# GNN layer on eight cores: edge and class bytes shared differently between ScalarE and VectorE, masks made in two operations, x and adjacency loaded further ahead

### Which function is being tuned?

```python
h = relu(layernorm(x))                                # x: 8192 x 256
e = leaky_relu(h @ a[:256] + (h @ a[256:]).T, 0.2)    # 8192 x 8192
U = softmax(where(adj > 0, e, -9e15), axis=1)         # adj: 8192 x 8192, 0 or 1
prop = 0.5 * U @ h
rowsum = sum(U * 0.5 * U, axis=1)
coe = sigmoid(temp)
xi = h * rowsum[:, None]
feat = coe[2] * (prop - xi) + (1 - coe[2]) * (h + prop - xi)
feat = sign(feat) * max(|feat| - 1e-6, 0)
pu = U @ feat
odd = coe[0] * (feat - coe[3] * pu) + (1 - coe[0]) * h0
even = pu + (feat - coe[3] * pu) * rowsum[:, None]
out = x + coe[1] * even + (1 - coe[1]) * odd
```

### What was edited?

- Start: all eight groups of x have a place of their own and are loaded without waits, then four adjacency halves, and six more behind the first f1 row; there are six buffers in place of five, and ScalarE makes the first edge halves early. The inverse root is seeded by a power on GpSimd in place of a square root on ScalarE; the sum of h is made by GpSimd, with one small matmul, in place of eight matmuls of 512 columns. The first values come in two groups of four tiles.
- Chunks: edge and class bytes carry one bit; VectorE makes mask 1 as class AND edge, and mask 2 as edge XOR mask 1, each in one operation with two tensors, with no code in between. In the other blocks ScalarE makes one of the four class tiles; in own blocks it makes five of the eight, and VectorE makes the second edge half of each chunk.
- Packing takes three operations in place of one.
- The last chunk of a block is multiplied half by half, and ScalarE takes the sums of the first half while the second runs.

```diff
-ADJ_SLOTS = 5
+ADJ_SLOTS = 6
...
+CLASS_SCALE = 2.0 ** 100
+MASK_BYTE = 8.0
+MASK_BITS = 0x08080808
+HOP1_M, HOP2_M = 2.0 ** 11, 2.0 ** 10
+ACT_K, ACT_K_B = 1, 5
...
+def by_vector(i):
+
+    return i >= 2 * NCH2 and i % 2 == 1
+
+
+def act_share(c):
+
+    jts = chunk(c)[4]
+    return range(jts - (ACT_K if c < NCH2 else ACT_K_B), jts)
...
             def load_half(i):
                 if i >= ADJ_SLOTS:
-                    sp.wait_ge(S["edge_done"], i - ADJ_SLOTS + 1)
+                    if by_vector(i - ADJ_SLOTS):
+                        sp.wait_ge(S["v_edge_done"], vector_edges(i - ADJ_SLOTS + 1))
+                    else:
+                        sp.wait_ge(S["edge_done"], act_edges(i - ADJ_SLOTS + 1))
                 sp.dma_start(adjb[:, i % ADJ_SLOTS, :], adj[i // 2, :, i % 2 * (CH // 2):(i % 2 + 1) * (CH // 2)])\
                     .then_inc(adj_in[i % ADJ_SLOTS], 16)
 
             def load_adj(c):
                 for i in (2 * c, 2 * c + 1):
-                    if i >= ADJ_SLOTS:
+                    if i >= EARLY:
                         load_half(i)
...
+            for g in range(2, NXG):
+                load_x(g)
             sp.dma_start(sig, temp.partition_broadcast(P)).then_inc(S["temp_in"], 16)
-            for i in range(ADJ_SLOTS):
+            for i in range(4):
                 load_half(i)
-            for g in range(X_SLOTS, NXG):
-                sp.wait_ge(S["tr_done"], pairs_to(XG * (g - X_SLOTS + 1)))
-                sp.wait_ge(S["vdots_done"], dots_to(XG * (g - X_SLOTS + 1)))
-                sp.wait_ge(S["own_done"], g - X_SLOTS + 1)
-                load_x(g)
-                if g == X_SLOTS:
-                    sp.wait_ge(S["f1_sb"], 1)
-                    sp.dma_start(f1_dram[0:IT], f1t[0:IT]).then_inc(S["f1_out"], 16)
-                    sp.wait_ge(S["f1_out"], 16)
-                    load_f1row(0)
+            sp.wait_ge(S["f1_sb"], 1)
+            sp.dma_start(f1_dram[0:IT], f1t[0:IT]).then_inc(S["f1_out"], 16)
+            sp.wait_ge(S["f1_out"], 16)
+            load_f1row(0)
+            for i in range(4, EARLY):
+                load_half(i)
...
+            def class_edge(c):
+                b, g, it, rows, jts = chunk(c)
+                if c == 0:
+                    act.wait_ge(S["f_first"], 3)
+                if c == 2:
+                    act.wait_ge(S["q_done"], 2)
+                if g == 0:
+                    act.wait_ge(f1row_in[b % 2], 16 * (b // 2 + 1))
                 if c >= 2:
-                    act.wait_ge(S["code_done"], c - 1)
-                for i in (2 * c, 2 * c + 1):
-                    act.wait_ge(adj_in[i % ADJ_SLOTS], 16 * (i // ADJ_SLOTS + 1))
-                    act.activation(edge[:, c % 2, i % 2 * (CH // 2):(i % 2 + 1) * (CH // 2)].bitcast(F8),
-                                   adjb[:, i % ADJ_SLOTS, :], ACT.Sigmoid, bias=step_bias, scale=STEP_SCALE,
-                                   saturate=False).then_inc(S["edge_done"], 1)
-
-            deviations(0)
+                    act.wait_ge(S["mask_done"], 2 * (c - 1))
+                for k in act_share(c):
+                    j = first_tile(c) + k
+                    act.activation(cmp[:, c % 2, k * rows:(k + 1) * rows], f1row[:, b % 2, 0:rows],
+                                   ACT.Relu, bias=big[:, j:j + 1], scale=CLASS_SCALE)\
+                        .then_inc(S["act_cmp_done"], 1)
+
+            def edge_half(i):
+                c = i // 2
+                act.wait_ge(adj_in[i % ADJ_SLOTS], 16 * (i // ADJ_SLOTS + 1))
+                act.activation(edge[:, c % 2, i % 2 * (CH // 2):(i % 2 + 1) * (CH // 2)],
+                               adjb[:, i % ADJ_SLOTS, :], ACT.Relu, scale=CLASS_SCALE).then_inc(S["edge_done"], 1)
+
...
+                if g == 3:
+                    edge_half(0)
+                if g == 5:
+                    edge_half(1)
...
+            def take_sums(b, half):
...
                 if c >= 2:
-                    step_edge(c)
+                    act.wait_ge(S["mask_done"], 2 * (c - 1))
+                    edge_half(2 * c)
+                    if c == block_end(b_out) + 1:
+                        take_sums(b_out, 1)
+                    if not by_vector(2 * c + 1):
+                        edge_half(2 * c + 1)
+                if 2 <= c + 1 < NCH1:
+                    class_edge(c + 1)
+                if c == block_end(b_out):
+                    take_sums(b_out, 0)
 
...
                 if i == 0:
-                    dve.wait_ge(S["sd_done"], g + 1)
-                    dve.reciprocal(rstd[:, ts], rstd[:, ts]).then_inc(chain, 1)
+                    dve.wait_ge(S["seed_done"], g + 1)
+                    dve.tensor_tensor(ytmp[:, ts], rstd[:, ts], rstd[:, ts], ALU.mult).then_inc(chain, 1)
...
+            def compare(c, ks):
+                b, g, it, rows, jts = chunk(c)
+                for k in ks:
+                    if k in act_share(c):
+                        continue
+                    if g == 0 and k == 0:
+                        dve.wait_ge(f1row_in[b % 2], 16 * (b // 2 + 1))
+                    j = first_tile(c) + k
+                    dve.tensor_scalar(cmp[:, c % 2, k * rows:(k + 1) * rows], f1row[:, b % 2, 0:rows], thr[:, j:j + 1],
+                                      MASK_BYTE, ALU.is_gt, ALU.mult).then_inc(S["cmp_done"], 1)
+
+            def edge_rest(c):
+
+                i = 2 * c + 1
+                dve.wait_ge(adj_in[i % ADJ_SLOTS], 16 * (i // ADJ_SLOTS + 1))
+                dve.tensor_scalar(edge[:, c % 2, CH // 2:], adjb[:, i % ADJ_SLOTS, :], 0.0, MASK_BYTE, ALU.is_gt,
+                                  ALU.mult).then_inc(S["v_edge_done"], 1)
+
+            def mask1(c):
+                dve.wait_ge(S["cmp_done"], compares(c + 1))
+                dve.wait_ge(S["act_cmp_done"], act_compares(c + 1))
+                dve.wait_ge(S["edge_done"], act_edges(2 * (c + 1)))
+                if c >= NCH2:
+                    dve.wait_ge(S["v_edge_done"], vector_edges(2 * (c + 1)))
+                if c >= 2:
+                    dve.wait_ge(S["mm_done"], c - 1)
+                dve.scalar_tensor_tensor(m1[:, c % 2, :].bitcast(U32), cmp[:, c % 2, :].bitcast(U32), MASK_BITS,
+                                         edge[:, c % 2, :].bitcast(U32), ALU.bitwise_and, ALU.bitwise_and)\
+                    .then_inc(S["mask_done"], 1)
+
+            def mask2(c):
+                dve.wait_ge(S["mask_done"], 2 * c + 1)
+                dve.scalar_tensor_tensor(m2[:, c % 2, :].bitcast(U32), edge[:, c % 2, :].bitcast(U32), MASK_BITS,
+                                         m1[:, c % 2, :].bitcast(U32), ALU.bitwise_and, ALU.bitwise_xor)\
+                    .then_inc(S["mask_done"], 1)
...
-            def compare(c):
-                b, g, it, rows, jts = chunk(c)
-                if g == 0:
-                    dve.wait_ge(f1row_in[b % 2], 16 * (b // 2 + 1))
-                for k in range(jts):
-                    j = first_tile(c) + k
-                    dve.tensor_scalar(cmp[:, c % 2, k * rows:(k + 1) * rows], f1row[:, b % 2, 0:rows], thr[:, j:j + 1],
-                                      CMP_BASE, ALU.is_gt, ALU.add).then_inc(S["cmp_done"], 1)
-
-            def encode(c):
-                dve.wait_ge(S["cmp_done"], compares(c + 1))
-                dve.wait_ge(S["edge_done"], 2 * (c + 1))
-                dve.tensor_tensor(code[:, c % 2, :].bitcast(U32), edge[:, c % 2, :].bitcast(U32),
-                                  cmp[:, c % 2, :].bitcast(U32), ALU.bitwise_and).then_inc(S["code_done"], 1)
-
-            def masks(c):
-                dve.wait_ge(S["code_done"], c + 1)
-                if c >= 2:
-                    dve.wait_ge(S["mm_done"], c - 1)
-                src = code[:, c % 2, :].bitcast(U32)
-                dve.tensor_scalar(m1[:, c % 2, :].bitcast(U32), src, M1_BITS, None, ALU.bitwise_and)\
-                    .then_inc(S["mask_done"], 1)
-                dve.tensor_scalar(m2[:, c % 2, :].bitcast(U32), src, M2_BITS, None, ALU.bitwise_and)\
-                    .then_inc(S["mask_done"], 1)
...
             def pack(c, n):
                 if n >= PK_SLOTS:
                     dve.wait_ge(pk_out[n % PK_SLOTS], 16 * (n // PK_SLOTS))
-                tiles_a, tiles_b = (code[:, c % 2, :].bitcast(U32).rearrange("p (b i x) -> p b i x", b=2, i=2)[:, :, i, :]
-                                    for i in range(2))
-                dve.scalar_tensor_tensor(pk[:, n % PK_SLOTS, :, :], tiles_b, 2, tiles_a, ALU.logical_shift_left,
-                                         ALU.bitwise_or).then_inc(S["pack_done"], 1)
+                dve.wait_ge(S["mask_done"], 2 * c + 2)
+                m1a, m1b, m2a, m2b = (m[:, c % 2, :].bitcast(U32).rearrange("p (b i x) -> p b i x", b=2, i=2)[:, :, i, :]
+                                      for m in (m1, m2) for i in range(2))
+                to = pk[:, n % PK_SLOTS, :, :]
```

(126 more changed lines are left out.)

202 lines of the change are left out of this document (91 added, 111 removed).

### What does the profiler show before the change?

One profiled execution on the slowest core, in us unless ns is written; L12 is line 12 of the kernel. 1 busy time (PEld: TensorE's weight loads), 2 busy tenths in 40 slices (PEclk: granted clock), 3 DMA queues, 4 the chain that ended last, 5 costly groups with the idle time before them and its releaser, 6 DMA issues.

```text
span 1083.8 us, 31194 instructions; the slowest of 8 cores (1071.5 to 1083.8 us)
## 1 busy us (share of the span) xinstructions
PE 838.8 (77%) x12551; PEld 809.0 (75%) x12551; DVE 972.8 (90%) x1741; ACT 609.5 (56%) x471; POOL 503.1 (46%) x600
## 2 busy tenths in 40 slices
PE   2894776756774766687778887979889989999886
PEld 2673776756764766686778887979889989999776
DVE  6666999989998999999999999999999989984756
ACT  3668788755765666667555565746555565620001
POOL 0000000486058106701563848486775657485755
PEclk9965889987997998698989999999999999999999
DMA  9704999999999999999997999899999989831121
GB/s 284 237 14 130 332 339 345 332 322 339 343 323 343 325 344 315 347 332 337 316 331 214 338 307 347 299 322 334 320 319 269 351 265 335 291 147 47 46 84 50
DMA packets 50629, 298.53 MB, mean 275 GB/s; under 512 B 5878, under 2 KB 9014, under 8 KB 16822
## 3 DMA queue, kind: packets, MB, share of 16 engines
q1 hardware_dynamic: 50486, 296.54, 82.8%
HBM read 289.41 MB, written 7.11 MB: 274 GB/s over the span
## 4 chain that ended last, share of the span: by engine, by line
DVE 35%; DMA 27%; PE 14%; issue 10%; ACT 7%; POOL 4%; SPq 1%; DVEq 0%; POOLq 0%; ACTq 0%
DMA adjb<-adj 25%; DVE cmp L714 18%; DVE code L720 7%; ACT edge L443 5%; DVE m L730 5%; PE acc L860 3%; PE acc L862 3%; PE acc L882 2%; PE acc L880 2%; DMA w<-x 2%; PE acc L819 1%; ACT w L453 1%; DVE sums L697 1%; DVE sums L687 1%; PE acc L826 1%
## 5 line engine op out<-in xcount | busy, mean ns | idle before, releaser
L880 PE MATMUL acc<-w,m 128*128 128x132 f16 x4096 | 537.9, 229 | 198.0 <-DVE m L730 186.6
L443 ACT ACTIVATE edge<-adjb,small 128x2048 fp8e4<-128x2048 f32 x256 | 505.8, 2001 | 264.2 <-DMA adjb<-adj 217.4
L880 PEld LDWEIGHTS acc<-w,m 128*128 128x128 fp8e4 x4096 | 424.4, 104 | 211.4 <-issue 211.1
L882 PE MATMUL acc<-w,m 128*128 128x132 f16 x4096 | 538.2, 232 | 0.2 <-issue 0.2
L714 DVE TENSOR_SCALAR cmp<-f1row,nodes 128x512 uint8<-128x512 f32 (+1 forms) x768 | 477.8, 688 | 0.0
L882 PEld LDWEIGHTS acc<-w,m 128*128 128x128 fp8e4 x4096 | 413.9, 101 | 3.4 <-issue 3.4
L720 DVE TENSOR_TENSOR code<-edge,cmp 128x1024 uint32<-128x1024 uint32 x128 | 168.4, 1316 | 19.5 <-ACT edge L443 18.9
L961 POOL TENSOR_TENSOR sums<-sums,low 128x528 f32<-128x528 f32 (+1 forms) x12 | 33.2, 2770 | 312.0 <-ACT low L513 311.6
L860 PE MATMUL acc<-w,m 128*128 128x128 f16 x1360 | 156.7, 219 | 0.0
L862 PE MATMUL acc<-w,m 128*128 128x128 f16 x1360 | 156.7, 219 | 0.0
L860 PEld LDWEIGHTS acc<-w,m 128*128 128x128 fp8e4 x1360 | 133.2, 98 | 0.0
(11 more groups left out here) (143 smaller groups left out, 807.9 us busy)
## 6 DMA issues: line engine op xcount, KB each, us to landing
adjb<-adj SPq DMA_DIRECT2D x256, 1024.0 KB, 13.5
w<-x SPq DMA_DIRECT2D x7, 1024.0 KB, 8.7
mask_scratch<-pk SPq DMA_DIRECT2D x23, 256.0 KB, 15.7
pk<-mask_scratch SPq DMA_DIRECT2D x23, 256.0 KB, 2.9
f1row<-f_scratch SPq DMA_DIRECT2D x4, 512.0 KB, 8.8
f1row<-f_scratch SPq DMA_DIRECT2D x8, 256.0 KB, 9.5
w<-x SPq DMA_DIRECT2D x2, 512.0 KB, 4.7
xh<-x_own SPq DMA_DIRECT2D x8, 128.0 KB, 8.5
```

Of the source, the lines that this page charges most:

```text
L443: act.activation(edge[:, c % 2, i % 2 * (CH // 2):(i % 2 + 1) * (CH // 2)].bitcast(F8), adjb[:, i % ADJ_SLOTS, :], ACT.Sigmoid, bias=step_ ...
L880: pe.matmul(acc[:, i, 0:2 * W], m1[:, c % 2, cs].bitcast(F8), w1[:, j, 0, :], start=first, stop=False, skip_group_check=True)
L882: last = pe.matmul(acc[:, i, 2 * W:4 * W], m2[:, c % 2, cs].bitcast(F8), w1[:, j, 1, :], start=False, stop=final, skip_group_check=True)
```

### How long did it take before?

| | |
|---|---|
| median of 3 runs | 1086.22 us |
| profiled execution, its time | 1085.29 us |
| its span | 1083.8 us |
| VectorE busy | 972.8 us, 90% |
| TensorE busy | 838.8 us, 77% |
| ScalarE busy | 609.5 us, 56% |
| GpSimd busy | 503.1 us, 46% |
| DMA | 298.53 MB, mean 275 GB/s |

### What did the forecast say?

The prediction took the DMA queue to bound the other blocks and VectorE the own blocks. Its terms summed as 1086 - 15.6 - 13 - 14 - 3 = 1040 us, range 1012 to 1068.

### Faster or slower?

Change in run time: -2.4%.

The changed kernel takes 1060.06 us (median of 4 runs, 1059.47 to 1060.46), the kernel before 1085.72 us: a ratio of 0.9763, 95% interval 0.9746 to 0.9779, 25.7 us less. Forecast were 1040 us and a range of 1012 to 1068.

What follows compares the result with a forecast made beforehand.

Steps and rivals of the forecast that it cites:

- Adjacency halves fetched ahead: Before the stream: ten adjacency halves fetched instead of five, 5 x 1.05 MB at 337 GB/s, 15.6 us saved, all on the path.
- A shorter start: Start: TensorE loses the row sums, square roots leave ScalarE, all x loads go first; estimated 13 us saved.
- Own blocks: Own blocks, VectorE per chunk: 7.1 us instead of 7.4, 0.3 x 64 = 20 us, taken as 14 us saved.
- sums by halves: Block ends: sums made by halves give perhaps 3 us.
- close behind: Own blocks: TensorE and the byte rate come close behind VectorE, so the 20 us gain is taken as 14.
- VectorE's relief in the other blocks buys nothing: The 64 chunks of the other blocks: less VectorE work gains nothing, as DMA share is 1.00 there.
- The tail is unchanged: Tail of stored masks: same matmuls and unpacks, so no term in the sum.
- The way to a slower kernel: Own blocks: GpSimd stretches VectorE's chunk to 8.1 us instead of 7.1; 64 us come back, about 1104 us; slower 0.08.

### Why the direction was right and the size was not

The main cause has two parts. In the own blocks (the second 64 chunks, with the second hop alongside) VectorE, busy for 99.9 of 100 us between 650 and 750 us before, was relieved of work by the new shares and no longer sets the pace alone; and the adjacency stream began with more of its halves (1 MB each) landed, which moved the stage of the other blocks (the first 64 chunks), bound by bytes, ahead. Each gave about half of the 25.7 us: the own blocks begin 12.6 us earlier and last 12.8 us less. With the four halves ahead of the stream taken away, the kernel was 11 us slower than the changed one; with the shares of ScalarE and VectorE put back, it took 1109.87 us, 2.0% more than the kernel before.

- "Adjacency halves fetched ahead, ten instead of five: 15.6 us". The mechanism is right. Five more halves are loaded, but the queue is fed again only at 98.4 us where it was at 93.3: 15.6 less 5.1 is 10.5 us by the issues. The own blocks began 12.6 us earlier (10.3 by the medians of the cores), and the run without four of the halves lost 11 us.
- "A shorter start: 13 us". This is the step that failed. The start did get shorter: the last dots (f1 and f2) are ready at 76.7 us instead of 87.2, and the first chunk matmul comes at 86.4 instead of 105.1. But this term was added to the one before, and the stage behind them is bound by bytes: it counts only how much has landed and when the queue runs on, and that is one term and not two. With the same short start, six halves loaded and the queue fed again at 97.8 us, the own blocks began at 498.9 us, before at 497.5. One half more and a feed 4.5 us later come to 1.4 us later by the bytes alone. The term was zero, within the few microseconds by which cores and occasions differ.
- "Own blocks: VectorE 7.1 us a chunk in place of 7.4, less a little as TensorE and the bytes come close: 14 us, and 3 for sums by halves". 12.8 us were measured for both (14.0 by the medians); what the sums by halves give was not measured by itself. The sum on VectorE is close, 7.0 us, by luck, with errors that cancel: compares 2.0 for 1.6, an edge half 1.4 for 2.1, masks 2.7 for 2.6, packs 0.9 for 0.7. VectorE was busy for 35 us less in the own blocks (429 for 464), and over 20 of them went into waits for others. The clause on TensorE and the byte rate "close behind" holds: taking 36 us of packing from VectorE gave nothing, nor did half of the second-hop matmuls, nor a sixteenth of the bytes (0.9753, 0.9764 and 0.9783 of the kernel before in the order bytes, matmuls, packing, against 0.9763). VectorE waited 3.2 us for adjacency in the changed kernel, 74.5 with less packing and 27.4 with fewer matmuls. Bytes and GpSimd lightened together gave 17.5 us, 10 of them in the tail, bytes and matmuls 8.7 us. Whether GpSimd's loop is a limit of its own is open, as less work on it also shortened VectorE's operations.
- "VectorE's relief in the other blocks buys nothing". It held: VectorE is busy for 292 of 350 us between 100 and 450 us, before for 335, and the DMA share stays at 1.00.
- "The tail is unchanged". It held: 100.9 us before, 101.4 after.
- The way to a slower kernel, GpSimd's work stretching VectorE's to 8.1 us a chunk, came in part. The compares were stretched: 695 ns on average, and 607 with seven of GpSimd's operations a block left out, which took 20 us off VectorE in the own blocks (409 for 429). The edge half cost 1.4 us instead of the 2.1 of the sum, so that the chunk stayed at 7.0. GpSimd became slower as well (below).

The masks in two operations with two tensors and the three packs are no gain by themselves: with them and the shares of before the own blocks took 520.7 us, in the kernel before 485.4.

### What carries over to other kernels?

In a stage bound by bytes, ask how many bytes have landed at a given moment and when the queue is fed again; a shorter start and a longer prefetch are two ways to say that, and their savings must not be added. When a saturated engine is relieved, price every other limit for the same unit of work (here a block of 59 us: bytes 57 us, VectorE busy for 54, TensorE for 52 on average and for all of the last one), as the gain ends at the first of them, and lightening any single one afterwards shows nothing. The waits of such a run still tell where the relief went, and a run that lightens two at once tells more than two runs that lighten one each, as long as neither cut relieves a third engine too.

### What did the runs show of the hardware?

Some of GpSimd's operations became longer as the shares changed, and others of the same form did not. Groups by form, before:

```profile
L984 POOL TENSOR_TENSOR t<-sums,nodes 128x256 f32<-128x256 f32 x8 | 10.0, 1253 | 1.2
...
L985 POOL TENSOR_TENSOR t<-sums,nodes 128x256 f32<-128x256 f32 x8 | 5.9, 740 | 1.4 <-POOL t L984 0.4
```

and after:

```profile
L1086 POOL TENSOR_TENSOR t<-sums,nodes 128x256 f32<-128x256 f32 x8 | 10.6, 1324 | 1.1
...
L1085 POOL TENSOR_TENSOR t<-sums,nodes 128x256 f32<-128x256 f32 x8 | 10.0, 1254 | 1.2
```

One multiplication takes 1324 ns in place of 740, the one ahead of it 1254 for 1253. Over all of GpSimd's fp32 operations of 128x256 elements in the own blocks the mean goes from 0.83 to 1.09 us. It is 0.93 in the run with 46 fewer two-tensor packing operations on VectorE, and 0.83 in the run with the new masks and packs and the shares of before. So the two-tensor masks did not lengthen GpSimd's work; it came with the new shares, and which of their operations does it was not isolated. GpSimd was busy in the own blocks for 300 us before, 355 after and 290 with the shares of before.

The Trainium skill, GPSIMD Engine Reference, "Key points", says that GpSimd shares its SBUF interfaces with VectorE and contends with VectorE instructions that have two SBUF inputs or run in a 2-port mode. That the two lengthen each other's operations is seen in the traces both ways (VectorE's compares 607 ns for 695 with less work on GpSimd, GpSimd's operations 0.93 us for 1.09 with fewer packs on VectorE); no run here shows by which of the two conditions.

VectorE's edge half of 2048 elements takes 1.22 us where nothing stretches it, as long as a mask operation of 1024 elements with two tensors:

```profile
504.34 1.22 DVE L730 TENSOR_SCALAR edge<-adjb 128x2048 uint8<-128x2048 f32 x1
...
507.67 1.22 DVE L741 SCALAR_TENSOR_TENSOR m<-cmp,edge 128x1024 uint32<-128x1024 uint32 x1
```

The forecast took the edge half at the rate of the compares, 2.1 us, and it cost 1.4 on average. The Trainium skill, VectorE: DVE Perf Modes, "The perf-mode tier table", puts an fp32 operation with one tensor at twice the rate of one with two, 1227 ns for 2048 elements; the trace agrees for the edge half, with uint8 as its output.
